# Projection setup of a two-block gated decoder: two row buffers, rows begun one cycle ahead, weight rounding spread over the cycles

## The edit

A second row buffer, in the space of `vv`, lets the rows of the next batch be loaded, measured (`query_stats`, `query_root`) and normalized in the cycle before. The first cycle's rows are loaded right behind the context, and on VectorE their statistics follow the weight splits and the context. Rounding, clipping and turning of the weights are dealt out: the magnitudes of `bw1` are summed in cycle 0, it is rounded and clipped in cycle 1 and turned between the key tiles of cycle 2; `bw2` is summed in cycle 2, rounded (two chunks by ScalarE, two by VectorE) and clipped in cycle 3 and turned between its value tiles. GpSimd stores keys, queries, values, in that order, and each batch has its own store semaphores. The loads for the first attention batch are put in another order: the query groups 0 and 1 and the residual rows come before the keys.

```diff
--- before.py
+++ after.py
+        x_rows = [xn, vv]
...
                 for b in range(B):
                     save_keys(b)
+                    save_queries(b)
                     save_values(b)
-                    save_queries(b)
...
                 load_context(0)
+                load_rows(0)
+                sp.dma_start(bq_col[:, :], bq.rearrange("(c p) -> p c", p=P),
+                             allow_slow_non_contiguous=True).then_inc(bias_cols_loaded, 16)
+                sp.dma_start(bk_col[:, :], bk.rearrange("(c p) -> p c", p=P),
+                             allow_slow_non_contiguous=True).then_inc(bias_cols_loaded, 16)
                 for k in range(4):
                     sp.dma_start(bw_in[:, k, :].rearrange("p (t c) -> p t c", t=FT // 4),
                                  bw1[BWC // C * P * k:BWC // C * P * (k + 1), :].rearrange("(t p) c -> p t c", p=P)
                                  ).then_inc(bw_loaded[0][k], 16)
-                    if k == 0:
-                        load_rows(0)
-                        sp.dma_start(bq_col[:, :], bq.rearrange("(c p) -> p c", p=P),
-                                     allow_slow_non_contiguous=True).then_inc(bias_cols_loaded, 16)
-                        sp.dma_start(bk_col[:, :], bk.rearrange("(c p) -> p c", p=P),
-                                     allow_slow_non_contiguous=True).then_inc(bias_cols_loaded, 16)
+                    if k == 1:
+                        sp.wait_ge(ctxT_psum, CT_)
+                        load_context(1)
+                        load_rows(1)
                 sp.dma_start(bv_row[:, :], bv.partition_broadcast(P)).then_inc(bias_rows_loaded, 16)
                 sp.dma_start(bo_row[:, :], bo.partition_broadcast(P)).then_inc(bias_rows_loaded, 16)
-                sp.wait_ge(ctxT_psum, CT_)
-                load_context(1)
                 sp.wait_ge(sh.x2_stored, 16 * B)
                 sp.wait_ge(qxT_psum, 2)
-                load_rows(1)
+                load_rows(2)
                 sp.wait_ge(ctxT_psum, 2 * CT_)
                 load_context(2)
                 sp.wait_ge(qxT_psum, 4)
-                load_rows(2)
+                load_rows(3)
+                sp.wait_ge(ctxT_psum, 3 * CT_)
+                load_context(3)
                 for k in range(4):
                     sp.wait_ge(bwT_psum, 2 * k + 2)
                     sp.dma_start(bw_in[:, k, :], bw2[P * k:P * (k + 1), :]).then_inc(bw_loaded[1][k], 16)
-                sp.wait_ge(ctxT_psum, 3 * CT_)
-                load_context(3)
-                sp.wait_ge(qxT_psum, 6)
-                load_rows(3)
-                sp.wait_ge(v_saved, 3 * 16)
+                sp.wait_ge(v_saved[2], 16)
                 sp.dma_start(m_in[:, :, :], rows(mask, 0)).then_inc(m_loaded, 16)
+                sp.wait_ge(qxT_psum, 8)
                 sp.dma_start(vv[:, :, :], rows(v_dram, 0)).then_inc(vv_loaded, 16)
-                sp.wait_ge(k_saved, 32)
-                sp.wait_ge(q_saved, 32)
+                sp.wait_ge(k_saved[0], 32)
+                sp.wait_ge(q_saved[0], 32)
+                load_queries(0, 0)
+                load_queries(0, 1)
+                sp.wait_ge(ctxT_psum, 4 * CT_)
+                sp.dma_start(x_in[:, :, :], rows(x_mid, 0)).then_inc(x_loaded, 16)
                 sp.wait_ge(bwT_psum, 16)
-                for g in range(GROUPS):
-                    load_keys(0, g)
-                    if g < 2:
-                        load_queries(0, g)
+                load_keys(0, 0)
+                load_keys(0, 1)
                 sp.wait_ge(v_psum, B * T)
                 for g in range(2, GROUPS):
+                    load_keys(0, g)
                     load_queries(0, g)
-                sp.dma_start(x_in[:, :, :], rows(x_mid, 0)).then_inc(x_loaded, 16)
...
-                def round_chunks(i):
+                def round_chunks(i, tiles):
                     act.wait_ge(bw_inv_ready, i + 1)
-                    for k in range(4):
+                    for k in tiles:
                         act.activation(bw_in[:, k, :], bw_in[:, k, :], ACT.Identity, scale=bw_inv[:, i:i + 1],
                                        bias=turn_col[:, 0:1]).then_inc(bw_rounded, 1)
...
                 def project(b):
-                    normed_queries(b)
-                    key_highs(b, range(2))
-                    if b == 0:
-                        magnitude(0, 0)
+                    more = b + 1 < B
+                    key_highs(b, range(1))
+                    if b == 2:
+                        turned_bw(0, (1,))
                     rounded_queries(b)
+                    key_highs(b, range(1, 2))
+                    if b == 2:
+                        turned_bw(0, (3, 5))
                     key_highs(b, range(2, 3))
+                    if b == 2:
+                        turned_bw(0, (7,))
                     query_scales(b)
                     turned_rows(b, (2, 3))
+                    if b == 3:
+                        round_chunks(1, (0,))
                     key_highs(b, range(3, CT_))
+                    if b == 3:
+                        round_chunks(1, (1,))
+                    query_highs(b)
+                    if b == 3:
+                        turned_bw(1, (1, 3, 5, 7))
                     if b % 2 == 0:
-                        for k in range(1 if b == 0 else 0, 4):
-                            magnitude(b // 2, k)
-                    query_highs(b)
-                    if b % 2:
-                        turned_bw(b // 2)
-                    if b + 1 < B:
-                        turned_context(b + 1, range(CT_))
+                        magnitude(b // 2, 0)
+                    if b == 1:
+                        round_chunks(0, (0, 1))
+                    if more:
+                        turned_context(b + 1, range(2))
                     if b % 2 == 0:
-                        round_chunks(b // 2)
+                        magnitude(b // 2, 1)
+                    if more:
+                        normed_queries(b + 1)
+                    if b % 2 == 0:
+                        magnitude(b // 2, 2)
+                    if b == 1:
+                        round_chunks(0, (2,))
+                    if more:
+                        turned_context(b + 1, range(2, CT_))
+                    if b % 2 == 0:
+                        magnitude(b // 2, 3)
+                    if b == 1:
+                        round_chunks(0, (3,))
...
+                normed_queries(0)
                 for b in range(B):
                     project(b)
...
                     pe.wait_ge(sx_ready, b + 1)
+                    if b % 2:
+                        pe.wait_ge(bw_inv_ready, b // 2 + 1)
                     for t in range(T):
                         mm = pe.transpose(psum[7][:, t * P:(t + 1) * P], scale_q[:, t:t + 1].to_broadcast([P, P]), ident[:, :])
                     mm.then_inc(sxrow_psum, 1)
                     if b:
                         pe.wait_ge(v_ready, b * T)
                     pe.wait_ge(xnq_rounded, b * T + T)
-                    turn_rows(xn, (2, 3))
+                    turn_rows(x_rows[b % 2], (2, 3))
...
                 def project(b):
                     if b:
                         pe.wait_ge(q_scaled, b * CT_)
-                    keys(b, range(3))
+                    keys(b, range(1))
+                    if b % 2:
+                        pe.wait_ge(sxrow_ready, b)
+                        bw_sums(b // 2)
+                    if b == 2:
+                        turn_bw(0, range(3))
+                    keys(b, range(1, 2))
+                    if b == 2:
+                        turn_bw(0, range(3, 6))
+                    keys(b, range(2, 3))
+                    if b == 2:
+                        turn_bw(0, range(6, 8))
                     query_rows(b)
                     keys(b, range(3, CT_))
                     queries(b)
-                    if b % 2:
-                        turn_bw(b // 2)
                     for t in range(T):
                         values(b, t)
+                        if b == 2 and t == 0:
+                            for ready in bwT_ready:
+                                pe.wait_ge(ready, 4)
                         if b + 1 < B:
                             context(b + 1, (t,))
-                    if b % 2 == 0:
-                        pe.wait_ge(sxrow_ready, b + 1)
-                        bw_sums(b // 2)
+                        else:
+                            turn_bw(1, range(3 * t, min(3 * t + 3, 8)))
...
+                for ready in bwT_ready:
+                    pe.wait_ge(ready, 8)
                 pe.wait_ge(v_ready, B * T)
...
+                    dve.wait_ge(bw_inv_ready, i + 1)
+
+                def round_chunk(link, i, k):
+
+                    link(dve.tensor_scalar(bw_in[:, k, :], bw_in[:, k, :], bw_inv[:, i:i + 1], TURN, ALU.mult, ALU.add))
                 def clip_chunk(i, k):
-                    dve.wait_ge(bw_rounded, 4 * i + k + 1)
```

(108 more changed lines are left out.)

16 lines of the change are left out of this document (8 added, 8 removed).

## What the kernel has to compute

```python
x = x + tanh(g_xattn[0]) * L0_xattn(layernorm(x), ctx, ctx)      # sigmoid attention
x = x + tanh(g_ffn[0])   * L0_ffn(layernorm(x), ...)             # top half of the rows, gelu
x = x + tanh(g_xattn[1]) * L1_xattn(layernorm(x), ctx, mask, ...)
x = x + tanh(g_ffn[1])   * L1_ffn(layernorm(x), W1, W2)

def L1_xattn(x, cond, mask, ...):              # 16 heads of 32
    q = w8a8_linear(x, wq, bq)                 # rows and weights rounded to 8-bit steps
    k = cond @ wk.T + bk                       # float32
    v = cond @ wv.T + bv
    attn = softmax(q @ k.T / sqrt(32) + mask)
    return w8a8_linear(attn @ v, wo, bo)

def L1_ffn(x, W1, W2):                         # W1 2048 x 512, W2 512 x 2048
    h = silu(act_quant(x) @ weight_quant(W1).T)
    return act_quant(h) @ weight_quant(W2).T

def weight_quant(w):
    scale = 1.0 / clip(mean(abs(w)), 1e-05)
    return clip(round(w * scale), -1.0, 1.0) / scale
```

## Baseline

| | before |
|---|---|
| median of three runs | 1189.18 us |
| span of the profiled execution | 1187.7 us |
| busy in the span: TensorE / VectorE / ScalarE | 944.3 / 749.9 / 576.4 us |
| busy in the span: TensorE weight loads / GpSimd | 647.3 / 88.0 us |

### Profiler output for the unedited kernel

The page is one execution under the profiler, slowest core; times in us unless marked ns, Lnnn a source line. Parts: engine busy times, 40 slices in busy tenths (PEclk is TensorE's granted clock), DMA queues, the critical chain, the costliest instruction groups (busy, mean ns, idle before and its releaser), DMA issues.

```text
span 1187.7 us, 16347 instructions
## 1 busy us (share of the span) xinstructions
PE 944.3 (80%) x5904; PEld 647.3 (54%) x5912; DVE 749.9 (63%) x1932; ACT 576.4 (49%) x1122; POOL 88.0 (7%) x73
## 2 busy tenths in 40 slices
PE   3999699999998396776737975999488983999757
PEld 2777567676765364655524632566245652556424
DVE  5888851616241455645527956799567985699665
ACT  3444221212111367276336944689166971689534
POOL 4433100000000001000000010000100001000010
PEclk9999899999999798887868987999789995999869
DMA  6330300201030835654595650064502662000000
GB/s 208 129 107 1 142 1 1 72 1 71 1 107 1 289 118 192 238 207 177 161 299 142 142 143 1 36 153 99 140 1 81 133 139 75 1 37 2 2 0 36
DMA packets 54528, 115.36 MB, mean 97 GB/s; under 512 B 6832, under 2 KB 6832, under 8 KB 53424
## 3 DMA queue, kind: packets, MB, share of 16 engines
q1 hardware_dynamic: 45648, 88.62, 25.8%
q0 software_dynamic: 6016, 25.17, 5.4%
q10 hardware_dynamic: 2784, 0.54, 0.2%
HBM read 84.95 MB, written 29.36 MB: 96 GB/s over the span
## 4 chain that ended last, share of the span: by engine, by line
PE 39%; DVE 12%; ACT 6%; issue 5%; SPq 3%; DMA 2%; POOL 1%; POOLq 0%; DVEq 0%; ACTq 0%
PE psum L1367 8%; PE psum L1384 6%; PE psum L1339 5%; PE psum L1408 5%; PE psum L1438 5%; PE psum L1449 2%; SPq L986 2%; PE psum L1228 1%; ACT qxT L1114 1%; PE psum L1230 1%; PE psum L1229 1%; ACT bw_in L1079 1%; DVE xn L1627 1%; PE psum L1424 1%; PE psum L1393 1%
## 5 line engine op out<-in xcount | busy, mean ns | idle before, releaser
L1638 DVE CUSTOM_DVE_ANT_0 psum<-psum,m_in 128x512 f32<-128x512 f32 x256 | 174.6, 700 | 30.0 <-issue 26.7
L1166 ACT ACTIVATE probs<-psum,neg_max 128x512 f32<-128x512 f32 x256 | 174.4, 689 | 34.6 <-DVE neg_max L1638 17.9
L1367 PE MATMUL psum<-ident,probs 128*128 128x128 f32 x1024 | 155.5, 275 | 0.0
L1339 PE MATMUL psum<-k,q 128*128 128x512 f32 x256 | 125.3, 494 | 26.2 <-ACT probs L1166 25.4
L1367 PEld LDWEIGHTS psum<-ident,probs 128*128 128x128 f32 x1024 | 128.4, 142 | 21.4 <-issue 4.2
L505 PE MATMUL psum<-w_sb,hT 128*128 128x512 f32 x256 | 115.2, 593 | 0.0
L1384 PE MATMUL psum<-probsT,vv 128*32 128x256 f32 x1024 | 81.0, 393 | 15.7 <-DVE probsT L1665 10.0
L389 ACT ACTIVATE hT<-psum,b_col 128x256 f32<-128x256 f32 x64 | 26.8, 470 | 136.3 <-PE psum L425 136.3
L1665 DVE COPY probsT<-psum 128x512 f32<-128x512 f32 x128 | 87.7, 685 | 2.7 <-PE psum L1367 2.6
L1157 ACT COPY probsT<-psum 128x512 f32<-128x512 f32 x128 | 74.9, 585 | 24.1 <-PE psum L1367 21.4
L423 PE MATMUL psum<-xselT_hi,w_hi 128*128 128x256 f32 x256 | 82.8, 323 | 4.2 <-ACT onehotT L383 4.2
(11 more groups left out here) (213 smaller groups left out, 1911.2 us busy)
## 6 DMA issues: line engine op xcount, KB each, us to landing
k<-k_dram SPq DMA_DIRECT2D x64, 256.0 KB, 4.9
q<-q_dram SPq DMA_DIRECT2D x64, 256.0 KB, 7.6
c_in<-in_ctx_dram SPq DMA_DIRECT2D x8, 1024.0 KB, 5.3
bw_in<-in_L_ffn_W_dram SPq DMA_DIRECT2D x8, 1024.0 KB, 9.0
xres<-in_x_dram SPq DMA_DIRECT2D x4, 1024.0 KB, 5.2
w_raw<-in_L_ffn_w_dram POOLq DMA_DIRECT2D x4, 1024.0 KB, 5.1
w_sb<-in_L_ffn_w_dram SPq DMA_DIRECT2D x1, 4096.0 KB, 13.6
x_mid_dram<-xres SPq DMA_DIRECT2D x4, 1024.0 KB, 4.5
```

Of the source, the lines that this page charges most:

```text
L1166: act.activation(probs[:, u % 4, :], psum[u % SCORE_BANKS][:, :], ACT.Exp, scale=-1.0, bias=neg_max[:, u:u + 1], accum_out=prob_sum[:, nt, ...
L1339: pe.matmul(psum[u % SCORE_BANKS][:, :], q4[:, h, nt * P:(nt + 1) * P], k4[:, h, :], start=True, stop=True).then_inc(score_psum, 1)
L1367: mm = pe.transpose(turn_bank(u)[:, l * P:(l + 1) * P], probs[:, u % 4, l * P:(l + 1) * P], ident[:, :])
L1638: dve.tensor_tensor_reduce(bank[:, :], bank[:, :], m_in[:, nt, :], -1.0, LOWEST, ALU.add, ALU.min, neg_max[:, u:u + 1]).then_inc(masked_re ...
```

## Forecast, written ahead of the run

TensorE was taken to set the pace in the projection setup, though often standing still. The terms were 39 + 6 + 4 + 19 - 5 - 5 = 58 us less, so 1189 - 58 = 1131 us, range 1116 to 1150 us.

## On the chip

Faster: a run takes 5.7% less time than it did.

The changed kernel takes 1120.18 us (median of four, 1117.54 to 1125.63) against 1188.24 us: a ratio of 0.9428, 95% interval 0.9386 to 0.947. The profiled spans are 1118.9 and 1187.7 us, 68.8 us apart.

A forecast was written before the change was run, and what follows sets the result against it.

The forecast's parts named there:

- Stops in the cycles: Projection setup: nearly all 38.6 us of TensorE waits go; VectorE's and ScalarE's packed order adds 5 us of new waits.
- Why the key low parts were late: Projection setup: VectorE computes key low parts only after ScalarE rounds weights and normalizes rows of the same cycle; 27.4 us wait.
- Clock: Projection setup: after each stop TensorE runs at a granted clock near half for some microseconds; removal worth 6 us.
- The start: Start of the setup: VectorE waits 12.0 us for rows before splitting weights; split first, 4 us of it counted as gained.
- The entry into attention: First attention steps: earlier query write and residual load save 19 us; key loads waiting for the last weight turn cost 5 us.
- The other side: Setup and attention entry: turn waits, engines holding each other up and piled-up loads add some 70 us, 1201 us; slower 0.03.

## Looking back

### Why the prediction was right

I forecast 1131 us, 58 us less; it came out 1120.2 us, 68 us less. The main cause is the one it put first: in the four cycles of the setup, from the third key tile to the last value matmul, TensorE had stopped 45.3 us and now stops 8.3 us, which with the faster clock made the cycles 44.0 us shorter, from 173.7 to 129.7 us. That is almost two thirds of the 68.8 us by which the span fell. Of the 10.8 us that the span fell beyond the forecast 58, the start of the setup gave 4.5, the cycles 4.0, the entry into attention 0.9 and the rest 1.4. With the weights' rounding, clipping and turning gathered in blocks again and the rows normalized in their own cycle again, the cycles took 175.8 us: all of the length came back, as 40.2 us of stops and a lower clock than before the change (0.85 against 0.87). Neither part is the cause alone: alone they cost the cycles 27.1 us (weights) and 19.5 us (rows).

- **Stops in the cycles.** The sum had 38.6 us of waits removed (27.4 us for key low parts, twice 5.6 us for turned weights) and 5 us of new waits from engines holding each other up, 34 us net. Measured: 37.0 us net. The old stops were 6.7 us larger, with small ones at the first value tile and the row turns that were not counted; the ones left are 8.3 us, so the 5 us that it put on new waits was low by 3 us.
- **Why the key low parts were late.** The prediction named ScalarE's rounding of the weights and the normalization of the rows together. Both count. With the rows alone put back TensorE stopped 5.3 us for key low parts in each of two cycles, and 6.4 us at weight turns of the cycle between them. With the weights alone put back it stopped 5.6 and 6.7 us at the seams to the second and fourth cycle (3.8 us for ScalarE's sums of magnitudes, 1.8 and 2.9 us for key low parts), and 5.6 and 1.25 us at each of the two turn blocks. With both put back the seams cost 10.5 us each, against 10.8 us in the kernel before.
- **Clock.** Estimated 6 us, measured 7.0 us as the part of the cycles' gain that no stop explains, of which 6.7 us show as the fall of TensorE's busy time for the same matmuls. Before, a 10.81 us stop was followed by matmuls 0.43 us apart for some microseconds, at a granted clock of 0.50 in the first two, against 0.23 us apart where it was 1.00; after the change the granted clock is 0.94 to 1.00 over the cycles. The Trainium skill, "TensorE: Matmul & The Clock Gate", section "What's actually happening", states that the clock has two levels, 1.2 and 2.4 GHz, and that activity gives the upper one; the two spacings agree with that.
- **The start.** The time up to the third key tile (the first that needs VectorE's low parts) was counted as 4 us shorter, of the 12.0 us that VectorE was said to wait for the rows; it was 8.5 us, more than twice as much. The 12.0 us are the rows' transfer; VectorE's wait for it was 11.0 us. The splits of the weights no longer wait for the rows, and the chain behind the context (statistics, root, normalization, maximum) delayed the third key tile less than I had counted: of the 12.0 us it took back 3.5 us, not 8. With VectorE's old order alone put back the third key tile again started 33.0 us into the setup, as before the change, against 24.5 us.
- **The entry into attention.** From the last value matmul to the first product with the values, 19 us were counted as removed and 5 us as a new wait for key loads, 14 us net; the measured net is 14.9 us. That it is so close is luck: both terms were too small, by about 8 and 7 us. Removed were stops of 27.4 us (19.26 us for the last query store, 7.35 us for the residual rows, 0.78 us): the two long ones stood one behind the other, and only the first was counted. The load of the residual rows, read as 9.55 us, took 17.0 us from issue to landing; 9.55 us is what the chain showed of it. New or left are 11.9 us, 8.75 us of it for the key loads, which cannot start before the last weight turn, 2.8 us ahead of the end of the last value matmul.
- **What hid behind what.** The two reorderings of the entry cannot be priced from the old trace one by one. With the query store put back last the entry grew by 9.6 us; with the order of the loads put back it grew by 21.1 us, though the old trace shows only a 7.35 us stop for the residual rows. There the stop for the query store ran while the residual rows' load still stood in line behind the key and query loads: it was issued at 611.25 us, 17 us after the first scores. Without that stop VectorE, which stood still for 18.34 us in it, would have come to the residual rows that much sooner, and waited an estimated 25 us for them (18.34 + 6.34). Stores from GpSimd and loads from SyncE lengthened each other here: the last query store took 18.6 us to land when it was issued last, beside the key and query loads, 12.8 us when it was issued 15.5 us earlier, and 6.4 us when these loads were moved behind it. The Trainium skill, "DMA: Bandwidth & Descriptors", section "Issuing engines are not separate DMA queues", says that transfers from sync and gpsimd run on the same 16 engines and interleave. The trace agrees: with the order of the loads put back these engines are 0.98 busy from 541 to 569 us, while loads from SyncE and the last value store from GpSimd are under way.
- **The other side.** The strongest way to a slower kernel was that TensorE waits at the spread weight turns and that loads pile up before the first scores, 70 us in all. At the turns the changed kernel stops only 2.7, 1.4 and 0.6 us. The loads did pile up, as the 8.75 us.

What stays open: the 1.2 us of the rest of the kernel, and why the clock was lower with both parts put back than before the change. What the second row buffer is worth by itself was not measured: every run keeps it.

### What to carry to other kernels

Look at the work that a slower engine does at the seam between two cycles. It can hold up the fast engine once in every cycle, and it can be taken away without making anything faster, by beginning the next cycle's head in this one and dealing the block out. Where two waits stand one behind the other at the entry of a stage, the second can be larger than it looks: the trace shows only what the first left over (here 7.35 us, where the stop was 21.4 us with the first one gone), so both have to be moved. And a stage that is shortened can bring the next stage's loads closer to their use: here 8.75 us of a gain went back that way.

### What the runs showed of the hardware

I had not expected how much a 1 MB transfer slows down where the loads of the next stage are queued: with the order of the loads put back the residual rows took 18.5 us to land behind the key and query loads (17.0 us in the kernel before), where the residual loads of the later batches in the same kernel took 6.1 to 6.3 us. A 1 MB store of queries took 18.6 us beside these loads and 6.4 us ahead of them.

Here a stop of TensorE cost more than its length. After a 10.81 us stop the granted clock was 0.50, and matmuls of the same size stood 0.43 us apart for some microseconds, instead of 0.23 us. The cycles that start behind a stop of 6.4 us had 3.3 us more TensorE busy time than the same cycles without it.
